# Binary convolution on 8 cores: sums of |w| on ScalarE and GpSimd, other pieces for GpSimd, and all orders anew

### What does this kernel compute?

```python
# x: (32, 128, 56, 56) f32; weight: (128, 128, 3, 3); bias0: (1, 128, 1, 1)
g  = _gn(x)                                  # group norm: 32 groups of 4 channels, eps 1e-5
ba = jnp.sign(g + bias0)
scaling = jnp.mean(jnp.abs(weight), axis=(1, 2, 3), keepdims=True)
out = x + conv3x3(ba, jnp.sign(weight) * scaling, padding=1)
```

### What was edited?

The sums of |w| over the taps leave VectorE: ScalarE takes |w| of the whole block (1152 columns), and GpSimd adds the nine taps in four steps (512, 256, 128 and 128 columns). GpSimd, which finished bottoms 1, 4 and 5, now finishes tops 0, 1, 3, 4 and bottom 2, with ScalarE scaling them first. Image 0 comes in four loads, not five. The zeroth matmul of each `gather` (eps) is done once for all images, and early; the first warm-ups wait for no load. Signs of the second third of the weights come before image 0's signs, `pack(0, 1)` comes after one and `pack(0, 2)` after three more statistics where it was none and six. Pieces 0 to 3 are convolved before their bottoms are taken off (piece 0's apart), with two warm-ups and `gather(2)` before piece 4. The stores follow the new order.

```diff
--- before.py
+++ after.py
@@ -50,24 +50,24 @@
 
 STAT = 8 * W
 STATS = PIX // STAT
-LOADS = [[(0, 2), (2, 4), (4, 5), (5, 6), (6, 7)]] + [[(0, 2), (2, 4), (4, 6), (6, 7)]] * (IMAGES - 1)
-WEIGHTS_AFTER = (0, 4)
+LOADS = [[(0, 2), (2, 4), (4, 6), (6, 7)]] * IMAGES
+WEIGHTS_AFTER = (0, 3)
 WEIGHT_PARTS = 3
 
 BIAS_COLUMNS = 16
 
-W_SUM_CUTS = [0, 42, 84, 128]
-
-
-STORES = [(0, 0, 0, 4), (0, 1, 4, 12), (1, 1, 0, 8), (0, 0, 4, 12), (0, 1, 12, 20), (0, 0, 12, 28), (1, 0, 16, 24),
-          (1, 1, 8, 24), (1, 0, 0, 16), (0, 1, 20, 28), (0, 1, 0, 4), (2, 1, 0, 12), (2, 1, 12, 20),
-          (1, 1, 24, 28), (2, 0, 12, 20), (1, 0, 24, 28), (2, 0, 0, 12), (3, 1, 0, 8), (2, 1, 20, 28),
-          (3, 0, 0, 8), (3, 1, 8, 16), (2, 0, 20, 28), (3, 0, 8, 16), (3, 1, 16, 24), (3, 0, 16, 24),
+W_ADDS = [(0, 4, 4), (0, 2, 2), (0, 1, 1), (0, 8, 1)]
+
+
+STORES = [(0, 0, 0, 4), (0, 0, 4, 12), (0, 0, 12, 28), (0, 1, 12, 20), (0, 1, 0, 4), (1, 1, 0, 8), (1, 0, 0, 16),
+          (0, 1, 4, 12), (1, 1, 24, 28), (1, 0, 16, 24), (0, 1, 20, 28), (1, 1, 8, 24), (2, 1, 12, 20),
+          (2, 1, 0, 12), (2, 0, 12, 20), (1, 0, 24, 28), (2, 0, 0, 12), (3, 1, 0, 8), (2, 1, 20, 28),
+          (2, 0, 20, 28), (3, 1, 8, 16), (3, 0, 0, 8), (3, 0, 8, 16), (3, 1, 16, 24), (3, 0, 16, 24),
           (3, 1, 24, 28), (3, 0, 24, 28)]
 
-WARM_UP = (7, 2, 3, 3)
-
-POOL_TOPS = ()
+WARM_UP = (7, 2, 1, 3, 3, 2)
+
+POOL_TOPS = (0, 1, 3, 4,)
 
 
 def store_at(n):
@@ -112,7 +112,7 @@
         w_and_bias = sb("w_and_bias", [C, TAPS * O + BIAS_COLUMNS])
         w_raw = w_and_bias[:, 0:TAPS * O]
         bias = w_and_bias[:, TAPS * O:TAPS * O + 1]
-        w_sums = sb("w_sums", [C, O])
+        w_abs = sb("w_abs", [C, TAPS * O])
         taps = sb("taps", [C, TAPS, O], F32R)
         scale = sb("scale", [O, 1])
         bottom_scale = sb("bottom_scale", [O, 1])
@@ -121,7 +121,7 @@
         minus_radix = sb("minus_radix", [C, C], BF16)
         same_group = sb("same_group", [C, C])
         place = sb("place", [C, GROUP_CH])
-        eps = sb("eps", [C, GROUP_CH, 3])
+        eps = sb("eps", [C, IMAGES, GROUP_CH, 3])
         half = sb("half", [C, 1])
         first_use = sb("first_use", [C, 1])
 
@@ -135,7 +135,7 @@
 
         psum = ctx.enter_context(nc.psum_tensor("psum", [O, 8, BANK], F32))
         gathered = [psum[:, SMALL, 16 * i:16 * i + 3 * GROUP_CH] for i in range(IMAGES)]
-        scale_ps = psum[:, BANKS - 1, C:C + 1]
+        scale_ps = psum[:, BANKS - 1, 2 * C:2 * C + 1]
 
         def sums(n):
             first, end = PIECES[n]
@@ -205,7 +205,8 @@
         place_ready = sem("place_ready")
         borders_ready = sem("borders_ready")
         taps_ready = sem("taps_ready")
-        w_sums_ready = sem("w_sums_ready")
+        w_abs_ready = sem("w_abs_ready")
+        w_sums_step = sem("w_sums_step")
         scale_in_psum = sem("scale_in_psum")
         scale_ready = sem("scale_ready")
 
@@ -275,8 +276,8 @@
             nc.gpsimd.tensor_scalar(minus_radix[:, :], eye[:, :], -RADIX / GRID, None, ALU.mult).then_inc(eye_ready, 1)
             nc.gpsimd.memset(ones[:, :], 1.0)
             nc.gpsimd.memset(half[:, :], 0.5)
-            nc.gpsimd.memset(eps[:, :, 0:2], 0.0)
-            nc.gpsimd.memset(eps[:, :, 2:3], EPS / GROUP_CH)
+            nc.gpsimd.memset(eps[:, :, :, 0:2], 0.0)
+            nc.gpsimd.memset(eps[:, :, :, 2:3], EPS / GROUP_CH)
             chain(nc.gpsimd.memset(same_group[:, :], 1.0))
             blocks = same_group[:, :].rearrange("p (g r) -> p g r", r=GROUP_CH)
             chain(nc.gpsimd.affine_select(out=blocks, in_=blocks, compare_op=ALU.is_ge, fill=0.0, base=0,
@@ -295,6 +296,15 @@
                 pool.wait_ge(group_ready, i + 1)
                 nc.gpsimd.tensor_tensor(std[i][:, :], group[i][:, 1:2], half[:, :], ALU.pow).then_inc(std_ready, 1)
 
+            def sum_taps(step):
+                into, more, count = W_ADDS[step]
+                pool.wait_ge(w_abs_ready, 1)
+                if step:
+                    pool.wait_ge(w_sums_step, step)
+                total = w_abs[:, into * O:(into + count) * O]
+                nc.gpsimd.tensor_tensor(total, total, w_abs[:, more * O:(more + count) * O],
+                                        ALU.add).then_inc(w_sums_step, 1)
+
             def add_bottom(n):
                 pool.wait_ge(scaled_bottom_ready[n], 1)
                 nc.gpsimd.tensor_tensor(pixels(n, 1), pixels(n, 1), runs(of_piece(scaled_bottom, n), n),
@@ -306,12 +316,18 @@
                                         ALU.add).then_inc(top_out[n], 1)
 
             make_std(0)
+            sum_taps(0)
+            sum_taps(1)
+            sum_taps(2)
+            sum_taps(3)
             make_std(1)
             make_std(2)
-            add_bottom(1)
-            add_bottom(4)
+            add_top(1)
+            add_top(0)
+            add_top(3)
+            add_bottom(2)
             make_std(3)
-            add_bottom(5)
+            add_top(4)
 
         @block.scalar
         def _(act):
@@ -321,6 +337,10 @@
                 nc.scalar.activation(taps[:, cut, :].rearrange("c t o -> c (t o)"),
                                      w_raw[:, cut.start * O:cut.stop * O], ACT.Sign).then_inc(taps_ready, 1)
 
+            def weights_abs():
+                act.wait_ge(w_loaded, 16)
+                nc.scalar.activation(w_abs[:, :], w_raw[:, :], ACT.Abs).then_inc(w_abs_ready, 1)
+
             def sign_rows(i, first, end):
                 rows = slice(i * IROWS + first, i * IROWS + end)
                 return nc.scalar.activation(sign[:, rows, :], image[:, rows, :], ACT.Sign, bias=offset[i][:, :])
@@ -361,32 +381,35 @@
 
             act.wait_ge(borders_ready, 1)
             sign_weights(0)
+            sign_weights(1)
             first_bottom_signs(0)
             first_top_signs(0)
             more_signs(0, 1)
-            sign_weights(1)
             sign_weights(2)
+            more_signs(0, 2)
             round_sums(0)
-            more_signs(0, 2)
+            weights_abs()
+            round_sums(2)
             round_sums(1)
+            round_sums(3)
             first_bottom_signs(1)
             first_top_signs(1)
             more_signs(1, 1)
-            round_sums(2)
             more_signs(1, 2)
             act.wait_ge(scale_ready, 1)
-            scale_bottom(1)
-            round_sums(4)
-            round_sums(3)
+            scale_top(3)
+            scale_top(1)
+            scale_top(0)
             first_bottom_signs(2)
             first_top_signs(2)
-            scale_bottom(4)
+            scale_bottom(2)
+            round_sums(4)
             more_signs(2, 1)
+            scale_top(4)
             round_sums(5)
-            scale_bottom(5)
-            round_sums(6)
             first_bottom_signs(3)
             first_top_signs(3)
+            round_sums(6)
             round_sums(7)
             more_signs(3, 1)
             round_sums(8)
@@ -426,12 +449,6 @@
                 dve.wait_ge(std_ready, i + 1)
                 nc.vector.tensor_scalar(offset[i][:, :], std[i][:, :], bias, group[i][:, 0:1],
                                         ALU.mult, ALU.subtract).then_inc(offset_ready, 1)
-
-            def sum_taps(part):
-                outputs = slice(W_SUM_CUTS[part], W_SUM_CUTS[part + 1])
-                dve.wait_ge(w_loaded, 16)
-                nc.vector.tensor_reduce(w_sums[:, outputs], w_raw.rearrange("c (t o) -> c o t", o=O)[:, outputs, :], AXES.X,
-                                        ALU.add, apply_absolute_value=True).then_inc(w_sums_ready, 1)
 
             def make_scale():
                 dve.wait_ge(scale_in_psum, 1)
@@ -482,65 +499,60 @@
             channel_stats(0)
             spread_channels(0)
             group_stats(0)
-            sum_taps(0)
             dve.wait_ge(w_loaded, 16)
             make_offset(0)
-            sum_taps(1)
-            sum_taps(2)
             stats(1, 0)
             pack(0, 0)
+            stats(1, 1)
             pack(0, 1)
-            stats(1, 1)
             stats(1, 2)
             stats(1, 3)
+            pack(0, 2)
             stats(1, 4)
             stats(1, 5)
             stats(1, 6)
-            pack(0, 2)
+            stats(2, 0)
             channel_stats(1)
-            stats(2, 0)
+            stats(2, 1)
             spread_channels(1)
-            stats(2, 1)
+            stats(2, 2)
             group_stats(1)
-            stats(2, 2)
             stats(2, 3)
+            stats(2, 4)
             make_offset(1)
-            stats(2, 4)
             stats(2, 5)
+            stats(2, 6)
+            make_scale()
+            channel_stats(2)
             pack(1, 0)
-            stats(2, 6)
+            spread_channels(2)
             pack(1, 1)
-            channel_stats(2)
             stats(3, 0)
-            spread_channels(2)
-            make_scale()
+            group_stats(2)
             pack(1, 2)
-            group_stats(2)
+            make_offset(2)
+            dve.wait_ge(scale_ready, 1)
```

(73 more changed lines are left out.)

### Where does the old version spend its time?

The page is one execution under the profiler, slowest core; times in us unless marked ns, Lnnn a source line. Parts: engine busy times, 40 slices in busy tenths (PEclk is TensorE's granted clock), DMA queues, the critical chain, the costliest instruction groups (busy, mean ns, idle before and its releaser), DMA issues.

```text
span 54.4 us, 639 instructions; the slowest of 8 cores (53.2 to 54.4 us)
## 1 busy us (share of the span) xinstructions
PE 42.9 (79%) x197; PEld 34.3 (63%) x197; DVE 43.4 (80%) x86; ACT 25.3 (47%) x34; POOL 11.3 (21%) x33
## 2 busy tenths in 40 slices
PE   0001999999958966999899999999999999999000
PEld 0001888789628934798496987758969787979000
DVE  0241686825999999999979999999899998977930
ACT  4600000030694871049986999963929506303200
POOL 5887000003000000210005609039800000000000
PEclk9999999999999999999999999999999999999975
DMA  0299599999989999995000340263999878999993
GB/s 0 55 337 291 163 276 284 278 330 298 296 302 342 316 344 317 358 315 231 26 0 0 92 165 14 112 225 136 370 377 406 314 299 290 330 371 375 370 370 125
DMA packets 6482, 13.47 MB, mean 247 GB/s; under 512 B 720, under 2 KB 4304, under 8 KB 6480
## 3 DMA queue, kind: packets, MB, share of 16 engines
q1 hardware_dynamic: 6480, 13.45, 74.1%
HBM read 7.02 MB, written 6.42 MB: 247 GB/s over the span
## 4 chain that ended last, share of the span: by engine, by line
PE 38%; DVE 27%; ACT 18%; DMA 8%; issue 3%; DVEq 1%
PE psum L609 21%; PE psum L562 13%; DVE chunk_stats L402 11%; DMA image<-x 8%; ACT sign L341 7%; ACT sign L326 5%; DVE packed L446 4%; DVE w_sums L433 4%; ACT bottom L345 3%; ACT scaled_bottom L351 3%; DVE image L451 3%; PE psum L585 3%; DVE image L456 2%; DVE offset L427 1%; DVE group L421 1%
## 5 line engine op out<-in xcount | busy, mean ns | idle before, releaser
L609 PE MATMUL psum<-packed,taps 128*128 128x448 f32 (+1 forms) x135 | 30.5, 372 | 1.1 <-DVE packed L446 1.1
L609 PEld LDWEIGHTS psum<-packed,taps 128*128 128x128 f32 x135 | 23.6, 189 | 4.4 <-DVE packed L446 2.1
L402 DVE BATCH_NORM_STATS2 chunk_stats<-image 128x6 f32<-128x448 f32 x28 | 16.0, 612 | 3.2 <-DMA image<-x 3.2
L562 PE MATMUL psum<-same_group 128*128 128x256 f32 x30 | 10.2, 508 | 5.3 <-DMA image<-x 5.3
L562 PEld LDWEIGHTS psum<-same_group 128*128 128x128 f32 x30 | 7.6, 262 | 7.2 <-issue 5.3
L345 ACT ACTIVATE bottom<-psum 128x448 f16<-128x448 f32 (+2 forms) x12 | 7.1, 601 | 8.6 <-PE psum L609 8.6
L446 DVE SCALAR_TENSOR_TENSOR packed<-sign 128x896 fp32r<-128x896 f16 (+3 forms) x10 | 8.4, 853 | 0.6 <-ACT sign L341 0.4
L451 DVE SCALAR_TENSOR_TENSOR image<-psum,scale,image 128x448 f32<-128x448 f32 (+2 forms) x11 | 8.4, 776 | 0.6 <-PE psum L585 0.6
L326 ACT ACTIVATE sign<-image,offset 128x392 f16<-128x392 f32 (+3 forms) x8 | 5.7, 755 | 6.7 <-DVE offset L427 6.6
L341 ACT ACTIVATE sign<-image,offset 128x1568 f16<-128x1568 f32 (+1 forms) x6 | 8.4, 1404 | 0.0
L296 POOL TENSOR_TENSOR std<-group,half 128x1 f32<-128x1 f32 x4 | 2.5, 636 | 25.1 <-DVE group L421 25.1
(11 more groups left out here) (34 smaller groups left out, 14.9 us busy)
## 6 DMA issues: line engine op xcount, KB each, us to landing
image<-x SPq DMA_DIRECT2D x11, 448.0 KB, 12.9
out<-image SPq DMA_DIRECT2D x16, 224.0 KB, 2.3
image<-x SPq DMA_DIRECT2D x6, 224.0 KB, 9.8
out<-image SPq DMA_DIRECT2D x3, 448.0 KB, 2.8
out<-image SPq DMA_DIRECT2D x6, 112.0 KB, 2.1
out<-image SPq DMA_DIRECT2D x2, 336.0 KB, 2.4
w_and_bias<-weight SPq DMA_DIRECT2D x1, 584.0 KB, 8.3
```

The source lines that it names most:

```text
L402: nc.vector.bn_stats(chunk_stats[i][:, c, :], image_rows(i, c * 8, (c + 1) * 8).rearrange("c h w -> c (h w)"))\
L562: nc.tensor.matmul(psum[:, BANKS - 1, 0:2 * C], same_group[:, :], same_group[:, :].unsqueeze(1).broadcast_to([C, 2, C]), start=True, stop= ...
L609: ins = nc.tensor.matmul(psum[:, c % BANKS, 0:columns(n)], taps[:, t, :], window(c, t), start=t == 0, stop=t == TAPS - 1, skip_group_check ...
```

### How fast was the old version?

| | |
|---|---|
| time, median of 3 runs | 56.2 us (56.14 to 56.5) |
| profiled execution | 56.18 us, span of its slowest core 54.4 us (all cores 53.2 to 54.4) |
| TensorE busy | 42.9 us (79%) |
| VectorE busy | 43.4 us (80%) |
| ScalarE busy | 25.3 us (47%) |
| GpSimd busy | 11.3 us (21%) |
| HBM | 7.02 MB read, 6.42 MB written, 247 GB/s over the span |
| granted TensorE clock, 35 to 50 us | 1.00 |

### What happened to the run time?

New time over old: 1.0146, so slower.

The changed kernel took 56.97 us (median of 4, 56.9 to 57.42) against 56.35 us for the kernel before in the same session: a ratio of 1.0146, 95% interval 1.0102 to 1.019. It is slower by 1.5%, about 0.8 us by the ratio, which uses the fast runs alone; the two medians lie 0.6 us apart.

The account below looks back on a forecast made before the run. The prediction took the end to follow TensorE's convolution start and the packs feeding it. With image 3's pack 0.7 us sooner and nothing shortening after it, 56.2 - 0.7 = 55.5 us, range 54.7 to 56.5.

Parts of the forecast that it names:

- TensorE's convolution is nearly gapless from 16.56 us on: TensorE, whole convolution: the end follows its start at 16.56 us and the packs that feed it.
- image 3's first pack comes 0.7 us sooner: VectorE, 2.8 us lighter in all: image 3's pack, at 39.38 us before, and the end come 0.7 us sooner.
- The convolution starts near 15 us: Start, image 0: earlier gather, offset and pack without weight sums ahead let piece 0 start 1.5 us sooner than 16.56.
- The gather that stood behind warm-ups: TensorE, image 0: its gather waited until 12.41 us; earlier warm-ups would let it start about 0.6 us sooner.
- Most of that is lost at piece 4: TensorE idles from about 23.5 to about 26 us, waiting for image 1's second pack; 0.4 us is gained at piece 4.
- Two bottoms, one eps and one gather less: TensorE behind piece 4: less work is left, another 0.8 us, but only if the packs keep up.
- GpSimd has room between 19 and 36 us: GpSimd: five additions of 1.6 us and some 3.5 us for four weight sums fit in that stretch.
- The strongest way to the other side: TensorE waits at piece 4, ScalarE makes image 2's signs late: 56.9 us; chance of slower by over 1% was 0.18.

### Why was the prediction wrong?

The main cause of the loss: the end of this kernel is its store stream, and the change leaves more of it for the end. From 48 us on, until they run out, the stores move 369 to 378 GB/s on nearly every core, in the kernel before and after. Up to 19 us behind image 1's offset the changed kernel had stored 2.31 MB instead of 2.74 MB; the 0.43 MB that are missing are worth an estimated 1.15 us at 373 GB/s. Of that, 0.9 us show: the end came 31.9 us behind the offset instead of 31.0, with 0.2 us more to the last result and 0.7 us more from there to the end (3.16 us instead of 2.47). With one late store of 224 KB left out, and all computation kept, the changed kernel was as fast as the one before (ratio 1.0001, 0.9962 to 1.0039).

Why they come late: the stores stand in one queue, each waiting for its rows, and around the packs of image 3 two things changed (top n and bottom n are the two halves of piece n). VectorE, not GpSimd, finished bottom 5 (two chunks), out at 42.7 us instead of 39.2, while GpSimd's last addition ended at 38.4 us; with that VectorE's bottoms between the two packs of image 3 took 3.4 us instead of 2.7, and the last pack came 19.95 us behind image 1's offset instead of 19.33. And half of top 5, out at 38.67 us, stood in the queue behind bottom 6, out at 41.05. With bottom 5 on GpSimd again, top 4 on VectorE and image 3's first pack ahead of bottom 1, but the changed queue, the kernel took 57.36 us; with the same computation (28.74 and 28.75 us to the last result) and the queue in the order of completion it took 56.24 us, ratio 1.0042 (1.001 to 1.0073) to the kernel before. The queue is thus worth 1.1 us there, and division and queue together account for about 1.0% of the 1.5%. In the change itself the shares of the queue and of the division are not separated: with one store moved, and nothing else, the ratio was 1.0094 (1.0044 to 1.0145) instead of 1.0146 (1.0102 to 1.019).

The forecast was 0.7 us sooner and the result is 0.8 us later. Two steps failed: of the gap, 0.9 us is computation (0.7 us sooner forecast, 0.2 us later measured) and 0.7 us is stores, for which the sum had no term. Point by point:

- *TensorE's convolution is nearly gapless from 16.56 us on, so the end follows its start and the packs that feed it.* This is the step behind most of the loss. The sum ended with the last result and had no term for the stores behind it, although the DMA engines of the page before are at 7 to 9 tenths in every slice but the last of the final 15 us. The computation did come 0.2 us later, the stores another 0.7 us.
- *VectorE is 2.8 us lighter, so image 3's first pack comes 0.7 us sooner, and the end with it.* This is the step that failed in the sum itself. VectorE was 1.3 us lighter in busy time, and the pack stood 15.74 us behind image 1's offset for 15.75 before. The chain to it runs over statistics, group sums and signs, none of which the change shortened. Part of the missing relief is a new collision: image 2's first pack took 1.69 us instead of 0.96, as GpSimd was adding at the same time.
- *The convolution starts near 15 us, 1.5 us sooner.* Right in direction: 15.67 for 16.56 us on the two cores shown, 15.3 for 15.8 as means over the eight, and 14.5 to 15.2 as means of the other profiled kernels with the same front. The gain is that of the first pack, which no longer stands behind weight sums on VectorE: from the spread (image 0's statistics, laid out for the group sums) to the first matmul of the convolution it took 4.4 us on four cores of the kernel before, and 3.6 on three of the changed one. The gather that stood behind warm-ups for 1.3 us was a matter of the core that the page shows; on six of the eight the gather began within 0.4 us of the spread. The earlier start bought nothing: with the front of the change, four more warm-ups and the rest as before the ratio was 1.0002.
- *Most of that is lost at piece 4, which still gains 0.4 us.* The first half was right, with the right reason (image 1's offset, and ScalarE's rounding of piece 3 ahead of its signs, which began 0.66 us behind the offset instead of 0.30), the second not: piece 4 began at 27.06 us, 0.44 us later than before. From image 0's offset to image 1's it took 10.0 us instead of 9.8, although 1.55 us of weight sums were gone from there: VectorE now waited 0.8 us for ScalarE's signs, and a fifth statistic of image 2 (0.55 us), which the prediction took as left where it was, had moved ahead of image 1's offset.
- *Two bottoms, one eps and one gather less for TensorE behind piece 4.* The eps and the gather are, but only one bottom is: that of piece 3 went ahead of piece 4, while piece 2's stood ahead of it already. And the take-off of bottom 6 went from a place where TensorE waited to the stretch between pieces 8 and 9, where twelve matmuls of the convolution, 2.84 us before, took 3.05 with it between them: 0.2 us. That this is the whole 0.2 us by which the last result is late was not tried alone.
- *GpSimd has room between 19 and 36 us.* The room was there, the time not: the weight sums took 3.38 us (3.5 estimated), but the last addition stands behind image 3's power and ended at 38.4 us.
- *The strongest way to the other side was TensorE waiting at piece 4 and ScalarE's longer list making image 2's signs late, at 56.9 us.* The time was nearly that, by luck: piece 4 was late, but it waited for its pack, and image 2's offset came 5.15 us behind image 1's instead of 6.20, with its signs right behind it.

### What carries over to other kernels?

When the DMA engines are full at the end, price a change by the bytes that are out at the time the stream fills, not by the end of the last instruction. When work is divided anew between engines, sort an in-order store queue again by the times at which pieces are out; in one division of the work tried here, that alone was worth 1.1 us of 57. Work taken from an engine pays only if the engine wasn't going to wait at that place anyway.

### What did the runs show of the hardware?

- VectorE and GpSimd held each other up. With bottom 5 moved back to GpSimd behind top 4, a scalar_tensor_tensor with both tensors in SBUF took 2.41 us instead of 0.68 while GpSimd added 896 columns; in the kernel before, two of the form with its sums in PSUM, three chunks together, took 1.73 us beside the same addition. In the changed kernel image 2's first pack, both tensors in SBUF, took 1.69 us instead of 0.96 beside GpSimd's additions, and the addition of 448 columns that overlapped its end took 1.89 us, where one took 1.15 before. By the Trainium skill, SBUF — State Buffer, "Who interferes with whom", a VectorE instruction with two SBUF inputs contends with a GpSimd instruction that reads SBUF, and one with at most one SBUF input, outside the 2-port modes, doesn't. The trace agrees: a chunk took 2.41 us instead of 0.68 with two SBUF inputs, and 0.58 us with one.
- With the front of the change alone, TensorE had nothing to do for 2.45 us, its granted clock then fell to 0.5 (1.2 GHz) on all eight cores, on one of them before that hole was over, and stayed there for some 3 us; the kernel took 56.99 us, ratio 1.0138. With four matmuls of no use in that hole the clock stayed at 1.0 (2.4 GHz), and it took 56.25 us, ratio 1.0002.
- With nothing but stores under way, from 48 to 50 us, all eight cores wrote at 369 to 377 GB/s each, before and after the change. HBM Reference, of the Trainium skill, gives an effective share of about 358 GB/s per core in its table of specifications; the stores measured here are some 4% above it. Not in every kernel: with bottom 5 on GpSimd and the changed queue, three kernels wrote at 344 to 372 GB/s from 50 to 52 us, about that share; why is open.
